# Adjacency loads 2 to 5 ahead of y's last two chunks, two more wall tiles, the second maximum one step later

### What does this kernel compute?

```python
def _l2norm(v):
    n = jnp.sqrt(jnp.sum(v * v, axis=-1, keepdims=True))
    return v / jnp.maximum(n, 1e-8)

def gnn(x, y, adj):
    cos = _l2norm(x) @ _l2norm(y).T
    masked = cos + (1.0 - adj) * -1e10
    P = jax.nn.softmax(masked, axis=-1)
    return 0.5 * (P @ y) + 0.5 * x

h = jnp.maximum(_layernorm(x, axis=-1), 0.0)      # x: (4096, 128) f32
out = x + gnn(h, y, adj)                          # y: (4096, 128), adj: (4096, 4096), f32
```

### What does the change do?

Adjacency loads 2 to 5 are issued ahead of y's last two chunks. Tiles 6 and 7 become wall tiles: VectorE's products with the adjacency go, and GpSimd and TensorE each get two operations more. The squares of y's second half come a step later; the last two groups of norms are floored and raised to the power -0.5 together. `y_bound` moves from step 13 to 14 and `y_max` from ahead of the low part of tile 12 to behind that of tile 13, with the reciprocals two steps later (17 for 15). TensorE's `turn(5)` moves from tile 12 to tile 14. GpSimd's order is changed to fit.

```diff
--- before.py
+++ after.py
@@ -44,18 +44,19 @@
 ACT_TILES = (0, 1, 2, 3, 4, 5, 8, 9, 10, 11) + tuple(range(EARLY_TILES, MT, 2))
 DVE_TILES = tuple(t for t in range(MT) if t not in ACT_TILES)
 
-FLOOR_GROUPS = ((0, 4), (4, 8), (8, 12), (12, 16), (16, 20), (20, 24), (24, 28), (28, 32))
+FLOOR_GROUPS = ((0, 4), (4, 8), (8, 12), (12, 16), (16, 20), (20, 24), (24, 32))
 SCALE_GROUPS = ((0, 2), (2, 4)) + FLOOR_GROUPS[1:]
 HALF = BATCH // 2
 
-WALL_TILES = (8, 9, 10, 11, 12, 14, 15, 17, 18, 20, 22, 24, 26, 28, 30)
+WALL_TILES = (6, 7, 8, 9, 10, 11, 12, 14, 15, 17, 18, 20, 22, 24, 26, 28, 30)
 WALL = 2.0 ** 36
 LAG = 1
 
-LATE_SQUARES = {4: (16, 18), 5: (18, 20), 6: (20, 22), 7: (22, 24), 8: (24, 26), 9: (26, 28), 10: (28, 30),
-                11: (30, 32)}
-FLOOR_STEPS = {6: 4, 8: 5, 10: 6, 12: 7}
-BOUND_STEP = 13
+LATE_SQUARES = {5: (16, 18), 6: (18, 20), 7: (20, 22), 8: (22, 24), 9: (24, 26), 10: (26, 28), 11: (28, 30),
+                12: (30, 32)}
+FLOOR_STEPS = {7: 4, 9: 5, 13: 6}
+BOUND_STEP = 14
+BOUND_TURN = 5
 
 DEV_STEPS = (22, 23)
 
@@ -191,11 +192,13 @@
             load_y(2)
             load_adj(0)
             load_adj(1)
-            load_y(3)
             load_adj(2)
             load_adj(3)
+            load_y(3)
+            load_adj(4)
+            load_adj(5)
             load_y(4)
-            for k in range(4, MT // ADJ_STEPS):
+            for k in range(6, MT // ADJ_STEPS):
                 load_adj(k)
             for i in range(NT // PER_BANK):
                 tiles = slice(i * PER_BANK, (i + 1) * PER_BANK)
@@ -262,27 +265,28 @@
             scale(0)
             y_scales(3)
             to_unit(2)
+            absences(6)
             y_scales(4)
+            absences(7)
             to_unit(3)
             absences(8)
             absences(9)
             absences(10)
+            absences(11)
             y_scales(5)
             to_unit(4)
-            absences(11)
             absences(12)
             y_scales(6)
             to_unit(5)
-            fold(0)
             absences(14)
             absences(15)
+            fold(0)
+            absences(17)
+            fold(1)
             y_scales(7)
             to_unit(6)
-            absences(17)
-            fold(1)
             absences(18)
             scale(1)
-            y_scales(8)
             absences(20)
             fold(2)
             to_unit(7)
@@ -524,16 +528,16 @@
             for t in range(LAG + 2, MT):
                 s = t - LAG + 2
                 mask(t)
+                weights_lo(t - LAG)
                 if s == BOUND_STEP + 1:
                     y_max(turned, 1)
-                weights_lo(t - LAG)
                 if s in LATE_SQUARES:
                     y_squares(*LATE_SQUARES[s])
                 if s in FLOOR_STEPS:
                     y_floor(FLOOR_STEPS[s])
                 if s == BOUND_STEP:
                     y_bound(MT, 1)
-                if s == BOUND_STEP + 2:
+                if s == BOUND_STEP + 3:
                     dve.wait_ge(y_scale_done, 2)
                     dve.reciprocal(y_rscale[:], y_scale[:]).then_inc(y_rscale_done, 1)
                     dve.wait_ge(y_rscale_done, 1)
@@ -686,10 +690,11 @@
                 if 0 < t < MT - AHEAD:
                     score(t + AHEAD)
                 b = t // BATCH + 2
-                if t % BATCH == 0 and 2 < b < BATCHES:
-                    if t == BOUND_STEP - 1:
-                        pe.wait_ge(ymax_done, 2)
+                if t % BATCH == 0 and 2 < b < BATCHES and b != BOUND_TURN:
                     turn(b)
+                if t == BOUND_STEP:
+                    pe.wait_ge(ymax_done, 2)
+                    turn(BOUND_TURN)
                 if t < MT - 2:
                     if t == 0:
                         pe.wait_ge(ymax_done, 1)
```

### What did one profiled run look like?

One profiled execution on the slowest core, in us unless ns is written; L12 is line 12 of the kernel. 1 busy time (PEld: TensorE's weight loads), 2 busy tenths in 40 slices (PEclk: granted clock), 3 DMA queues, 4 the chain that ended last, 5 costly groups with the idle time before them and its releaser, 6 DMA issues.

```text
span 71.3 us, 1631 instructions; the slowest of 8 cores (69.6 to 71.3 us)
## 1 busy us (share of the span) xinstructions
PE 59.8 (84%) x559; PEld 40.6 (57%) x559; DVE 58.7 (82%) x140; ACT 51.9 (73%) x133; POOL 47.3 (66%) x63
## 2 busy tenths in 40 slices
PE   0079999995998699979994899999999999999800
PEld 0033544533674486658663577686777866799700
DVE  0075859989999999999999969599989999996550
ACT  5139479867799799995962699949799999972000
POOL 5803947488956099999997999999963999100000
PEclk9999999999999999999999999999999999999999
DMA  0979999899999999999820000000000000000022
GB/s 8 274 189 289 389 285 182 269 326 402 386 315 345 345 345 352 303 343 326 310 78 0 0 5 0 0 9 0 0 0 0 0 0 9 0 0 0 5 75 72
DMA packets 3464, 11.11 MB, mean 156 GB/s; under 512 B 384, under 2 KB 640, under 8 KB 3456
## 3 DMA queue, kind: packets, MB, share of 16 engines
q1 hardware_dynamic: 3456, 11.01, 47.7%
HBM read 10.75 MB, written 0.26 MB: 154 GB/s over the span
## 4 chain that ended last, share of the span: by engine, by line
PE 59%; DVE 24%; issue 7%; DMA 4%; ACT 1%; DVEq 1%
PE scores L599 7%; PE sums L632 7%; PE scores L652 7%; PE sums L633 7%; PE sums L630 7%; DVE w_lo L469 7%; PE scores L602 7%; PE scores L605 7%; DVE scores L462 5%; DVE v L432 5%; DMA x_sb<-x 4%; PE scores L609 3%; PE turned L641 3%; DVE squares_y L410 2%; DVE yt_lo L428 2%
## 5 line engine op out<-in xcount | busy, mean ns | idle before, releaser
L630 PE MATMUL sums<-v,w_hi 128*128 128x129 f16 x128 | 23.4, 220 | 0.8 <-DVE v L432 0.8
L632 PE MATMUL sums<-v,w_hi 128*128 128x128 f16 x128 | 23.4, 222 | 0.0
L633 PE MATMUL sums<-v,w_lo 128*128 128x129 f16 x128 | 23.4, 218 | 0.0
L351 ACT ACTIVATE w_hi<-scores 128x512 f16<-128x512 f32 x32 | 19.1, 597 | 4.5 <-DVE scores L462 4.3
L469 DVE SCALAR_TENSOR_TENSOR w_lo<-scores,w_hi 128x512 f16<-128x512 f32 x32 | 21.7, 680 | 0.5
L340 ACT ACTIVATE scores<-scores 128x512 f32<-128x512 f32 x32 | 19.0, 597 | 0.0
L599 PE MATMUL scores<-xt_hi,yt_hi 128*128 128x512 f16 x32 | 12.2, 380 | 2.8 <-DVE w_lo L469 2.6
L630 PEld LDWEIGHTS sums<-v,w_hi 128*128 128x128 f16 x128 | 12.4, 96 | 3.7 <-issue 1.2
L632 PEld LDWEIGHTS sums<-v,w_hi 128*128 128x128 f16 x128 | 12.4, 97 | 2.6
L633 PEld LDWEIGHTS sums<-v,w_lo 128*128 128x128 f16 x128 | 12.7, 99 | 0.0
L605 PE MATMUL scores<-xt_hi,yt_lo 128*128 128x512 f16 x32 | 12.1, 379 | 0.0
(11 more groups left out here) (80 smaller groups left out, 81.4 us busy)
## 6 DMA issues: line engine op xcount, KB each, us to landing
adj<-adj_t SPq DMA_DIRECT2D x16, 512.0 KB, 17.5
y_sb<-y SPq DMA_DIRECT2D x3, 512.0 KB, 11.0
y_sb<-y SPq DMA_DIRECT2D x2, 256.0 KB, 4.2
x_sb<-x SPq DMA_DIRECT2D x1, 256.0 KB, 3.1
out<-result SPq DMA_DIRECT2D x2, 128.0 KB, 2.0
```

Source lines behind the costliest of these rows:

```text
L351: act.activation(w_hi[:, t % W_SLOTS, :], weights_of(t), ACT.Copy, scale=PSCALE).then_inc(hi_ready, 1)
L630: pe.matmul(bank[:, o:o + ACC_W], hi, high, start=(t == 0 and j % PER_BANK == 0), stop=False, skip_group_check=True)
L632: pe.matmul(bank[:, o:o + D], hi, low, start=False, stop=False, skip_group_check=True)
L633: return pe.matmul(bank[:, o:o + ACC_W], lo, high, start=False, stop=(t == MT - 1), skip_group_check=True)
```

### How long did it take before?

| what | before |
|---|---|
| median of 3 runs | 73.18 us (73.16 to 73.48) |
| the profiled execution | 73.06 us |
| its span, slowest core (core 3) | 71.3 us |
| spans of the eight cores | 69.6 to 71.3 us |
| TensorE busy | 59.8 us, 84% |
| VectorE busy | 58.7 us, 82% |
| ScalarE busy | 51.9 us, 73% |
| GpSimd busy | 47.3 us, 66% |
| DMA traffic | 11.11 MB, nearly all before 37 us |

### Did it help?

Slower: a run takes 1.2% more time than it did.

The changed kernel takes 74.36 us (73.34 to 75.8) against 73.18 us (72.62 to 74.46), medians of 20 runs each: slower by 1.25%, ratio 1.0125 with a 95% interval of 1.0089 to 1.016. The profiled execution took 73.53 us, its slowest core (core 5) 71.7 us.

A forecast was written before the change was run, and what follows sets the result against it. VectorE sets the pace until 39.5 us, then TensorE; tile 17's scores start near 37.5, the later turn gives much back, tile 16's sums gain about 0.3 us, VectorE's shorter queue a little: 0.4 us in all, 72.8 us, range 72.0 to 73.7.

The forecast's parts named there:

- new waits ahead of the scores of tiles 20 and 21: On TensorE, behind the later turn of batch 5: it meets new waits before these scores; no size given.
- the sums of tile 16 were to start 0.3 us earlier than before: On TensorE: these sums, which began near 47.2 us, start about 0.3 us earlier, as the rescaling's idle time absorbs most delay.
- the end of VectorE's rescaling of the sums, 46.9 us: On VectorE: 0.86 us of idle time before the rescaling absorbs most of the delay, so it ends near 46.9 us.
- Its sum from the turn to the end of the rescaling, 5.2 us: From batch 5's turn, ending near 41.7 us, to VectorE's rescaling, ending near 46.9; the reciprocals add 0.36 us.
- VectorE could then be there over 2 us earlier: VectorE reaches tile 17's scores over 2 us earlier, freed of two masks of some 0.6 us and with other work moved behind.
- tile 17's scores near 37.5 us: On TensorE: these scores start near 37.5 us instead of 39.53; waits of 2.6 us may go, two wall products of 0.22 come.
- The turn at 41.7: On TensorE: batch 5's turn, behind two more tiles, ends near 41.7 us, 0.7 later than the 41.01 before.
- the way from there: On TensorE from 37.5 us to the turn's end: scores of 0.87, 0.87, 0.65, two sums of 0.69, turn of 0.44.
- The strongest way to slower: GpSimd's two extra walls slow VectorE, TensorE keeps 1 us of waits, turn ends at 42.7: 73.8 us; slower had chance 0.20.

### Why was the prediction wrong?

The forecast was 72.8 us, slightly faster; it came to 74.36, ratio 1.0125, slower and outside the range of 72.0 to 73.7.

**The main cause** is one that the forecast named, as new waits ahead of the scores of tiles 20 and 21, and gave no price: the turn of batch 5, moved two tiles later on TensorE, leaves TensorE too little work to cover the way from the turn through ScalarE and VectorE back to a free bank. In the changed kernel TensorE stands 1.91 us there, on all eight cores. With the second maximum and the turn put back and all else of the change kept, the kernel took 72.76 us, 0.9961 of before (0.9931 to 0.9991); with that move alone in the kernel before it took 75.15 us, 1.027 (1.0201 to 1.0339); with the turn one tile earlier the wait was 0.57 us and the time 72.74. These runs move the maximum together with the turn, but in the changed kernel's trace the maximum is done at 40.3 us and the turn begins at 42.02, so it is not the maximum that the turn waits for. The way is so long because the split of batch 5 kept its place in ScalarE's and VectorE's loops: ScalarE stands 3.47 us ahead of it, with tile 16's scores ready and their exponential behind it.

**The step that failed: the sums of tile 16 were to start 0.3 us earlier than before.** The forecast put their start at the end of VectorE's rescaling of the sums, 46.9 us, and put those waits at nothing. Its sum from the turn to the end of the rescaling, 5.2 us, came out near, 5.1 us (42.64 to about 47.7), partly by luck: the reciprocals took 0.54 us on this way and not 0.36, `v` 0.66 and not 0.90. But the sums do not hang on the rescaling alone. The bank for tile 21's scores is free only after the low part of tile 16, at 47.02, and then TensorE still has those scores and the next turn to do, 1.26 us. So the sums of tile 16 began at 48.28, and in the kernel before at 47.22. A forecast gain of 0.3 us became a loss of 1.06 between the slowest cores of the two traces, and of 0.5 us between the medians of the eight cores. By these rows the way behind the turn is 5.64 us and not 5.2: with a turn at 41.7 us, as forecast, the sums would have started at 47.3 us, no gain (an estimate).

**"VectorE could then be there over 2 us earlier", tile 17's scores near 37.5 us: near on most cores, too early on the slowest.** The median of the eight cores began them at 37.5 us, 1.84 us earlier than before; core 5, the slowest, at 38.21, against 39.53 on the slowest before. VectorE did stand four times for ScalarE's high parts between 26 and 32 us, 1.22 us in all on core 5, so a part of the two masks' time was not kept.

**The turn at 41.7: it ended at 42.64 on core 5**, 0.7 us of that because its tile 17 was later than thought, 0.2 us because the way from there took 4.43 us and not 4.2. On the median of the eight cores it ended near 42.0.

**The clock was not thought of at all.** Behind the 1.9 us wait the granted clock of single cores falls to about half, 1.2 of 2.4 GHz, for some 4 us in part of the executions: seen as 0.55 and 0.60 in two stretches of 2 us on a core of the kernel with the walls put back, and as 0.50 at the lowest on two cores of the kernel with the later turn alone. In the changed kernel's own trace no core fell; there the low means of other executions stand for it. Since the time is that of the slowest of eight cores, one is enough: at least one core had a low mean in 7 of 12 compared executions of the changed kernel, 74.3 us against 73.53 without. With the wait filled by products of zeros no core had one in 10 executions, and the ratio was 1.0077 (1.0037 to 1.0117) for 1.0125 (1.0089 to 1.016); the intervals overlap, so this share of the loss is rough. The Trainium skill, "TensorE: Matmul & The Clock Gate", Part 1, says of the array's clock that "the default state is throttled, and activity releases the throttle"; the trace with the walls put back agrees, with 1.00 before the wait, 0.55 behind it, and 1.00 again from 48 us on, TensorE having been busy throughout in between.

**"The strongest way to slower"**, GpSimd's two extra walls slowing VectorE, was not the way: with the two walls put back the ratio was 1.0133 (1.0045 to 1.022), no better than with them. Its number, 73.8 us, and its end of the turn, 42.7 us, came near by luck.

Open: what the loads' order, the walls, the later squares and the joined norms gain one by one. Together, without the later turn, they gain 0.4% (0.1 to 0.7%). Open too is the later turn with its split moved later in ScalarE's and VectorE's loops. Tile 20's scores need that split as well; its low half ends near 43.9 us and the sums of tile 14 at 43.3, so some 0.6 us of the wait would be left by these rows, an estimate.

### What carries over to other kernels?

When an operation moves later in one engine's order, count the work that this engine still has between it and the first operation that needs its product through the other engines; where the way round is longer (here 2.5 us from the turn's end to tile 15's low part, against 0.7 us of sums), the difference is a wait, whatever was freed earlier. Look at where the other engines take that product in their own order: what stands behind it there waits too, though its data are ready. Follow every way that meets at the next point, not only the one that had idle time on it. The wait of TensorE in the middle of a dense stretch also cost its clock on some cores, and with eight cores the time is that of the unluckiest; here products that nobody needs, put into the wait, kept the clock and took no time in the trace.

### What did the runs show of the hardware?

Behind a wait of 1.9 us in a stretch that was otherwise nearly full the granted clock fell, on some cores and in some executions only: seen in place on three cores, in the kernel with the walls put back and in the one with the later turn alone. By their means 9 of 96 cores were low in the compared executions of the changed kernel, and none of 80 with the same schedule and the wait filled with products of zeros. Where the longest wait in the main loop was 1.0 or 0.57 us, none of 72 and none of 80 were; of the kernel before, with 1.3 us, 1 of 248, and where its clock fell no trace shows. Behind a wait of 1.53 us near the start the clock fell to 0.50 on one core of the kernel with the maximum and the turn put back.

Joining two of GpSimd's powers into one gained little in the changed kernel: the two had taken 1.13 and 1.01 us before, four columns each, as GpSimd's timeline before shows,

```profile
33.47 1.13 POOL L226 TENSOR_TENSOR unit_scale_y<-floored_y,neg_half 128x4 f32<-128x4 f32 x1
...
39.49 1.01 POOL L226 TENSOR_TENSOR unit_scale_y<-floored_y,neg_half 128x4 f32<-128x4 f32 x1
```

and the eight columns take 2.08 us in the timeline after:

```profile
36.38 2.08 POOL L229 TENSOR_TENSOR unit_scale_y<-floored_y,neg_half 128x8 f32<-128x8 f32 x1
```

With the maximum and the turn put back, and with the turn one tile earlier, the same eight columns took 1.64 us, so the columns alone do not set the time; what does was not tried.
